# Two sparse graph-attention layers over 4096 nodes: both halves of the weights in one stationary operand, the output projection inside the attention loop, and the adjacency words packed by the transposing matmuls

## The chip, the cores and the metric

The kernel runs on one NeuronCore of a Trainium2 chip. The metric is the device time of one execution in microseconds, lower is better. PE is TensorE, PEld its weight load, DVE VectorE, ACT ScalarE, POOL GpSimd, SP SyncE.

## What is computed

`x` is 4096 x 512, `adj` a 4096 x 4096 matrix of zeros and ones (about 0.4% ones, symmetric, with a full diagonal). Two layers follow each other:

```python
def _L0_gnn_ref(x, adj, W, a_origin, a_dst):
    mx = jnp.einsum('nf,hfd->hnd', x, W)
    s_i = jnp.einsum('hnd,hd->hn', mx, a_origin)
    t_j = jnp.einsum('hnd,hd->hn', mx, a_dst)
    logits = s_i[:, :, None] + t_j[:, None, :]
    masked = jnp.where(adj[None] > 0, logits, neg_inf)
    attn = jax.nn.softmax(masked, axis=-1)
    out_h = jnp.einsum('hij,hjd->hid', attn, mx)
    return jnp.transpose(out_h, (1, 0, 2)).reshape(N, H * D)

def _L1_gnn_ref(node_matrix, adjacency_matrix, Wks, Wqs, Wvs, Wo):
    q, k, v = (einsum of node_matrix with Wqs, Wks, Wvs)
    scores = jnp.einsum('hqk,hmk->hqm', q, k) * kd ** (-0.5)
    scores = scores + IDENTITY_BIAS * eye - MASK_VAL * (1.0 - adj)
    att = jax.nn.softmax(scores, axis=-1)
    return jnp.einsum('hqm,hmk,hko->qo', att, v, Wo)

h = jnp.maximum(_layernorm(x), 0.0);  x = x + _L0_gnn_ref(h, adj, ...)
h = jnp.maximum(_layernorm(x), 0.0);  x = x + _L1_gnn_ref(h, adj, ...)
```

There are 8 heads of 64 columns in both layers.

## The kernel before

Nodes are worked on in 32 tiles of 128. Five stages follow one another, each a block of its own with semaphores between its engines: the values of layer 0, `gat_attention` (layer 0's attention), `project` (queries, keys, values and the lists of keys of layer 1), `gathered_attention` (layer 1's attention) and `output_projection`. Exact arithmetic in 16 bits is got by splitting a float into a high and a low half, and multiplying both.

**`gat_attention`.** In layer 0 the softmax weight of a key does not depend on the query, so attention is one product of the 0/1 adjacency with exponentials times values (`emx`). For each tile of 128 rows `cast_rows` (DVE, L643) turns the 4096 floats of a row into bf16 zeros and ones; PE turns them over in four groups of eight 128 x 128 blocks (`turn`, L582, into the PSUM tile `psT` of bf16, two banks in turn); ACT copies a group to `colsT` (L624); and PE multiplies `colsT` with `emx` (L602, 32 matmuls of 260 columns for a group, 128 for a tile). Beside it PE multiplies each block with `powers` (L585, 10 columns), which packs the zeros and ones of the tile into 16-bit words and tells which key tiles are seen; DVE copies these from `psB` to `bits` and `seen` once for a tile (`read_words`, L650 and L651). PE turns tile t+1 group by group between the products of tile t. DVE's `finish` divides, adds the residual and takes the statistics of the row.

**`gathered_attention`.** `project` has made for each tile of 128 queries a list of 14 slots of 128 keys. Slots 0 to 5 serve the tile's first 64 queries, 9 to 13 the other 64, and 6 to 8 both. A slot with one half of the queries is a unit: 17 units for a tile (`UNITS`, `NU`). POOL gathers the key and value rows of a slot by an indirect DMA (L1736). For a slot PE turns the keys of eight heads (`turn`, L1772, 8 transposes), ACT keeps them (`keep`, L1834). For a unit PE makes the scores (`score`: one matmul of 512 columns that adds the mask, L1789, and 16 of 64 columns, L1792), ACT takes the exponential (`weigh`, L1841), DVE rounds it to f16 (`split`, L1921: the high half `phi`) and takes the rest (L1924: the low half `plo`). `phi` and `plo` are 128 queries wide: slots with one half have zeros for the other. For a slot, not a unit, PE then multiplies them as stationary operands with the values (`apply`, L1804 to L1806: three matmuls for a head, of 65, 64 and 65 columns: high by high with the column that sums, high by low, low by high). At the end of a tile ACT copies the sums out of PSUM, DVE takes the reciprocal and multiplies (`finish`, L1929 and L1933), and SP stores 128 x 512 floats to the DRAM tensor `att`.

The order on PE is written out by hand: at step u `score` of unit u+2, then `turn` of the slot four ahead if u begins a slot, then `apply` of the slot if u ends it. `score` waits until the exponential of three units ago has left its PSUM bank (`psS`, a ring of three), `apply` until DVE has made the low half. ACT and DVE follow the same numbering; DVE does the parts of the masks (`masks`, L1894, L1903, L1912, L1883) ahead of `split` at fixed steps.

**`output_projection`.** SP loads `att` and the residual `x1` back, four tiles at a time. For a tile PE turns the 128 x 512 floats (L2429, 4 transposes), ACT and DVE split them into halves (`atT`, L2418, L2449), PE multiplies with the halves of `Wo` (`split_matmuls`, L157, 12 matmuls of 512 columns), DVE adds the residual (L2460), and SP stores. A flag that DVE and POOL raise at the end of `gathered_attention` (`raise_flag`, L165 to L174) decides whether a slow, general path recomputes `att` before this stage; with these inputs it is not taken.

## Time and profile before

| | |
|---|---|
| median of 3 runs | 2170.5 us (2168.97 to 2171.15) |
| time of the profiled execution | 2170.1 us |
| its span in the trace | 2168.5 us |
| mean granted clock of PE | 0.967 of full speed |
| PE busy | 2000.2 us, 92% of the span, 33551 matmuls |
| DVE, ACT, POOL busy | 1305.1, 1086.6, 750.9 us |
| DRAM read and written | 396.49 and 52.50 MB |

The busy time of PE counts a matmul from its start to its end, and matmuls overlap; what one costs in a stream is the distance from its start to the next one's start, and that is read from the timeline.

### The profile page before, as it was taken

Reading aid. Unit: us, or ns where it says so; the run is one execution under the profiler, and the core shown is the slowest. Engines: PE = TensorE matmul, PEld = TensorE weight load, DVE = VectorE, ACT = ScalarE, POOL = GpSimd, SP = SyncE. Lnnn points to the kernel's source line nnn. Section 1 sums busy time; section 2 is a strip of 40 time slices with the busy share of each in tenths; the row PEclk is TensorE's granted clock in tenths of the full one; section 3 lists DMA queues with packets and bytes.
Section 4 is the critical chain, followed back from the end, with each engine's and each line's share of the span. In section 5 each row is a group of like instructions: output and inputs, shape, how many; then the busy total and the mean of one; then the engine's idle time right before and its main releaser. Section 6 shows DMA issues by size and latency. Waiting matters only on the chain. (4 is left out here: it accounts for less than half of the span.)

```text
span 2168.5 us, 83511 instructions
## 1 busy us (share of the span) xinstructions
PE 2000.2 (92%) x33551; PEld 1614.8 (74%) x33551; DVE 1305.1 (60%) x2535; ACT 1086.6 (50%) x1532; POOL 750.9 (35%) x753
## 2 busy tenths in 40 slices
PE   3896999999999598988969999999999999999698
PEld 1455888888888343444548999999999999999554
DVE  4654333333332358777747777777777777777544
ACT  2662222222222333222147888888888888888411
POOL 1000000000000005999955555555555555555100
PEclk9998999999999799999979999999999999999899
DMA  5005444434441462232279999999999999999384
GB/s 179 0 0 214 149 177 157 145 145 169 168 147 68 109 170 83 86 110 84 74 258 303 311 313 314 318 322 322 317 317 315 310 315 314 317 319 322 112 293 155
DMA packets 170311, 450.08 MB, mean 208 GB/s; under 512 B 58803, under 2 KB 62900, under 8 KB 166134
## 3 DMA queue, kind: packets, MB, share of 16 engines
q0 software_dynamic: 64912, 266.50, 36.1%
q1 hardware_dynamic: 100998, 119.64, 17.2%
q10 hardware_dynamic: 4320, 62.92, 7.6%
q8 instruction: 45, 0.74, 0.1%
q14 instruction: 36, 0.29, 0.0%
HBM read 396.49 MB, written 52.50 MB: 207 GB/s over the span
## 5 line engine op out<-in xcount | busy, mean ns | idle before, releaser
L1736 POOL DMA_INDIRECT gt_kv<-key_value_rows,all_key_at x448 | 477.4, 1066 | 442.9 <-PE gt_psO L1806 421.1
L602 PE MATMUL ga_psO<-l_emx,ga_colsT 128*128 128x260 f16 x4096 | 473.9, 273 | 0.0
L1834 ACT ACTIVATE gt_kT<-gt_psK 128x1024 f16<-128x1024 f16 x448 | 456.0, 1018 | 14.6 <-PE gt_psK L1772 14.5
L602 PEld LDWEIGHTS ga_psO<-l_emx,ga_colsT 128*128 128x128 bf16 x4096 | 386.7, 97 | 54.7
L1924 DVE TENSOR_TENSOR gt_plo<-gt_e,gt_phi 128x512 f16<-128x512 f32 x544 | 376.7, 692 | 80.4 <-DVE gt_phi L1921 9.7
L1841 ACT ACTIVATE gt_e<-gt_psS 128x512 f32<-128x512 f32 x544 | 325.5, 598 | 182.0 <-PE gt_psS L1792 181.2
L1804 PE MATMUL gt_psO<-gt_kv,gt_phi 128*128 128x65 f16 x3584 | 376.2, 193 | 3.2 <-DVE gt_plo L1924 0.9
L1792 PEld LDWEIGHTS gt_psS<-gt_q,gt_kT 128*128 128x128 f16 x8704 | 328.3, 98 | 65.9 <-issue 1.8
L1805 PE MATMUL gt_psO<-gt_kv,gt_phi 128*128 128x64 f16 x3584 | 376.6, 195 | 0.8 <-issue 0.8
L1806 PE MATMUL gt_psO<-gt_kv,gt_plo 128*128 128x65 f16 x3584 | 375.2, 192 | 0.4 <-issue 0.4
L1792 PE MATMUL gt_psS<-gt_q,gt_kT 128*128 128x64 f16 x8704 | 343.6, 193 | 0.6 <-issue 0.6
L1804 PEld LDWEIGHTS gt_psO<-gt_kv,gt_phi 128*128 128x128 f16 x3584 | 334.2, 96 | 8.1 <-issue 6.1
L1806 PEld LDWEIGHTS gt_psO<-gt_kv,gt_plo 128*128 128x128 f16 x3584 | 333.4, 99 | 0.9 <-issue 0.9
L1805 PEld LDWEIGHTS gt_psO<-gt_kv,gt_phi 128*128 128x128 f16 x3584 | 333.2, 97 | 0.5 <-issue 0.5
L624 ACT ACTIVATE ga_colsT<-ga_psT 128x1024 bf16<-128x1024 bf16 x128 | 131.0, 1024 | 403.5 <-PE ga_psT L582 403.5
L1921 DVE CAST gt_phi<-gt_e 128x512 f16<-128x512 f32 x544 | 233.9, 430 | 115.2 <-PE gt_psO L1806 93.0
L1336 POOL TENSOR_SCALAR pj_hot<-all_slot_of,pj_slot 128x128 f16<-128x128 f16 x264 | 261.1, 1014 | 103.7 <-DVE pj_slot L1575 103.7
L1772 PE MATMUL gt_psK<-all_ident,gt_kv 128*128 128x128 f16 x3584 | 275.6, 220 | 13.8 <-DMA gt_kv<-key_value_rows,all_key_at 13.8
L174 POOL PARTITION_ALL_REDUCE ga_bad<-ga_bad x1 | 0.4, 386 | 670.6 <-DVE ga_bad L166 670.6
L1772 PEld LDWEIGHTS gt_psK<-all_ident,gt_kv 128*128 128x128 f16 x3584 | 208.9, 98 | 14.6 <-issue 14.6
L1789 PE MATMUL gt_psS<-gt_mask,all_mask_ident 128*128 128x512 f16 x544 | 206.2, 379 | 5.0 <-issue 3.4
L157 PE MATMUL pj_psP<-pj_w,pj_hT 128*128 128x512 f16 x780 | 179.6, 385 | 1.5 <-DVE pj_hT L1492 1.5
(194 smaller groups left out, 2024.4 us busy)
## 6 DMA issues: line engine op xcount, KB each, us to landing
ga_rows<-in_adj ACTq DMA_DIRECT2D x30, 2048.0 KB, 7.6
key_value_rows<-pj_row SPq DMA_DIRECT2D x32, 514.0 KB, 3.1
gt_q<-query_tiles SPq DMA_DIRECT2D x128, 128.0 KB
l0v_xm<-in_x SPq DMA_DIRECT2D x8, 1024.0 KB
ga_xt<-in_x SPq DMA_DIRECT2D x32, 256.0 KB
x<-ga_x SPq DMA_DIRECT2D x32, 256.0 KB
pj_h<-x SPq DMA_DIRECT2D x8, 1024.0 KB
query_tiles<-pj_query SPq DMA_DIRECT2D x64, 128.0 KB, 2.5
```

Of the source, the lines that this page charges most:

```text
L602: mm = nc.tensor.matmul(psO[:, k, b, 0:sh.GC], colsT[:, k, j * P:(j + 1) * P], emx[:, j, q, b * sh.GC:(b + 1) * sh.GC], start=j == 0 and q ...
L1336: eq = nc.gpsimd.tensor_scalar(hot_of(T)[:, j, :], c.slot_of[:], slot[:, T, j:j + 1], None, ALU.is_equal)
L1736: nc.gpsimd.indirect_dma_start(out=kv[:, j, :], out_offset=None, in_=rowD, in_offset=bass.IndirectOffsetOnAxis(ap=key_at[:, T, j:j + 1], a ...
L1772: tr = nc.tensor.transpose(psK[:, j % 2, h * P:(h + 1) * P], kv[:, j, h * P:(h + 1) * P], c.ident16[:])
L1792: mm = nc.tensor.matmul(psS[:, par, h, :], kT[:, j % KEYS, h * P:(h + 1) * P], q[:, half, h, part, :], start=False, stop=part == 1, skip_g ...
L1804: nc.tensor.matmul(to, phi[:, buf, h, :], kv[:, j, v0:v0 + OC], start=j == 0 and h % HB == 0, stop=False, skip_group_check=True)
L1805: nc.tensor.matmul(to[:, 0:dh], phi[:, buf, h, :], kv[:, j, v0 + OC:v0 + VC], start=False, stop=False, skip_group_check=True)
L1806: mm = nc.tensor.matmul(to, plo[:, buf, h, :], kv[:, j, v0:v0 + OC], start=False, stop=j == SL - 1, skip_group_check=True)
L1834: nc.scalar.activation(kT[:, j % KEYS, :], psK[:, j % 2, :], ACT.Copy).then_inc(keys_ready, 1)
L1841: nc.scalar.activation(e[:, par], psS[:, par], ACT.Exp, scale=scale / W_SCALE).then_inc(exp_done, 1)
L1921: nc.vector.tensor_copy(phi[:, buf, :, qs], e[:, par]).then_inc(hi_done, 1)
L1924: nc.vector.tensor_tensor(plo[:, buf, :, qs], e[:, par], phi[:, buf, :, qs], ALU.subtract).then_inc(lo_done, 1)
```

## The change

**Layer 0.** The identity and `powers` stand side by side in one constant, `turner`, of 128 + 10 columns. One ordinary matmul for a block (138 columns, into f32 PSUM) replaces the transpose and the matmul with `powers`. Three blocks fit in a bank, so a group has six blocks in two banks, the sixth group of a tile two blocks in one, and there are six groups for a tile. ACT copies the 128 columns of each block, DVE reads words and marks from the same banks (three instructions for a group) after ACT has, and PE may write a pair of banks again only when DVE has read it (`words_read`). `cast_rows` is done group by group too.

**Layer 1.** High and low exponentials of a unit's 64 queries lie side by side in one operand of 128 columns (`weight`, a ring of 6 units). `apply` is done for a unit with two matmuls for a head (65 and 64 columns), and rows 0 to 63 of the result hold the high half's product, 64 to 127 the low half's. Each half of the queries has its own two banks (`psO`), so ACT copies 64 rows x 520 columns (`copy`) and DVE adds the other 64 rows (`add`), for each half once in a tile. The zeros, and the DVE instructions that set them, are gone. `psS` is a ring of two banks.

**Output projection.** It is done in the loop for the tile before: PE turns the normalised rows at steps 7 and 9 (`turn_att`, 2 transposes of f32 each, into bank 1 of `psK`), ACT and DVE split them (`att_high`, `att_low`, 256 columns each time), PE multiplies at step 12 into bank 0 of `psS` (`project`), DVE adds the residual (`finish`), SP loads the residual and stores the result. The store of `att` is gone. `output_projection` runs only when the flag is raised. The loops of this stage have one tile for a turn, where they had two.

Layer 0, with the table of groups, `turn`, the copy and `read_words`:

```diff
-    NG = NT // TG
     BW = sh.BW
     WC = BW + 2
-    assert NG == 4
+    TC = P + WC
+    IN_BANK = 512 // TC
+    TG = 2 * IN_BANK
+    NG = -(-NT // TG)
+    assert NG % 2 == 0
...
+        def group(g):
+
+            return g * TG, min(NT, g * TG + TG)
+
+        def turned_tiles(g, c0, c1):
+
+            n = group(g)[1] - group(g)[0]
+            banks = -(-n // IN_BANK)
+            each = n // banks
+            return psT[:, g % 2, 0:banks, 0:each * TC].rearrange("p b (m c) -> p b m c", c=TC)[:, :, :, c0:c1]
...
             def turn(t, k, g):
-                if g == 0:
-                    pe.wait_ge(cast, t + 1)
-                    pe.wait_ge(words_read, t + 1)
-                pe.wait_ge(cols_ready, NG * t + g + 1)
+                pe.wait_ge(cast, NG * t + g + 1)
+                pe.wait_ge(words_read, NG * t + g + 1)
                 pe.sem_inc(waited, 1)
-                for j in range(TG):
-                    last = nc.tensor.transpose(psT[:, g % 2, j * P:(j + 1) * P], rows01[:, k, (g * TG + j) * P:(g * TG + j + 1) * P], c.ident_bf[:])
+                a, b = group(g)
+                for j in range(a, b):
+                    m = j - a
+                    last = nc.tensor.matmul(psT[:, g % 2, m // IN_BANK, m % IN_BANK * TC:(m % IN_BANK + 1) * TC], rows01[:, k, j * P:(j + 1) * P], c.turner[:],
+                                            start=m % IN_BANK == 0, stop=m % IN_BANK == IN_BANK - 1 or j == b - 1, skip_group_check=True)
                 last.then_inc(turned, 1)
-                for j in range(g * TG, (g + 1) * TG):
-                    last = nc.tensor.matmul(psB[:, k, j * WC:(j + 1) * WC], rows01[:, k, j * P:(j + 1) * P], c.powers[:],
-                                            start=j == 0, stop=j == NT - 1, skip_group_check=True)
...
-                    nc.scalar.activation(colsT[:, k, g * TG * P:(g + 1) * TG * P], psT[:, g % 2, 0:TG * P], ACT.Copy).then_inc(cols_ready, 1)
+                    a, b = group(g)
+                    nc.scalar.activation(by_bank(colsT[:, k, a * P:b * P].rearrange("p (j c) -> p j c", c=P), g, b - a), turned_tiles(g, 0, P), ACT.Copy).then_inc(cols_ready, 1)
...
-            def read_words(t, k):
-
-                dve.wait_ge(worded, NG * t + NG)
+                cols = slice(group(g)[0] * P, group(g)[1] * P)
+                nc.vector.tensor_scalar(rows01[:, k, cols], rows[:, k, cols], 0.0, None, ALU.is_gt).then_inc(cast, 1)
+
+            def read_words(t, g):
+
+                dve.wait_ge(cols_ready, NG * t + g + 1 + 2)
                 dve.sem_inc(waited, 1)
-                of = psB[:, k, 0:NT * WC].rearrange("p (n w) -> p n w", w=WC)
-                nc.vector.tensor_copy(bits[:, :, ds(t * BW, BW)], of[:, :, 0:BW])
-                nc.vector.tensor_scalar(seen[:, ds(t, 1)].rearrange("p o a n -> p (o n) a"), of[:, :, BW:WC], 0.0, None, ALU.is_gt).then_inc(words_read, 1)
+                a, b = group(g)
+                nc.vector.tensor_copy(by_bank(bits[:, a:b, ds(t * BW, BW)], g, b - a), turned_tiles(g, P, P + BW))
+                for z in range(2):
+                    last = nc.vector.tensor_scalar(by_bank(seen[:, ds(t, 1), z, a:b].rearrange("p o n -> p n o"), g, b - a), turned_tiles(g, P + BW + z, P + BW + z + 1), 0.0, None, ALU.is_gt)
+                last.then_inc(words_read, 1)
...
-                        read_words(t + 1, 1 - k)
+                    for g in range(NG):
+                        if not (last and k == 1):
+                            read_words(t + 1, g)
+                        if not last:
+                            cast_rows(t + 2, k, g)
                     finish(t, k)
```

Layer 1, with the banks and rings, and PE's side:

```diff
-        psS = s.ps("psS", [P, RING, H, HQ])
-        psO = s.ps("psO", [P, 2, 512])
+        psS = s.ps("psS", [P, 2, H, HQ])
+        psO = s.ps("psO", [P, 2, 2, 512])
 
...
+            def turn_att(T, part):
+                if part == 0:
+                    pe.wait_ge(att_ready, T)
+                    pe.wait_ge(keys_ready, T * SL if isinstance(T, int) and T == NT else T * SL + 10)
+                else:
+                    pe.wait_ge(att_lo, 2 * T + 1)
+                to = psK[:, 1, 0:2 * AC].bitcast(F32)
+                pe.sem_inc(waited, 1)
+                for m in range(AC // P):
+                    tr = nc.tensor.transpose(to[:, m * P:(m + 1) * P], att[:, part * AC + m * P:part * AC + (m + 1) * P], c.ident[:])
+                tr.then_inc(att_turned, 1)
...
+                    pe.wait_ge(keys_ready, T * SL + j + 1)
+                if u == 15 and not plain:
+                    pe.wait_ge(y_ready, T)
+                elif begun:
+                    pe.wait_ge(exp_done, T * NU + u - (0 if u == 14 else 1))
...
-            def apply(T, j):
-                pe.wait_ge(lo_done, T * NU + ENDS[j] + 3)
-                if j == 0:
-                    pe.wait_ge(o_copied, T + 1)
+            def project(T):
+                pe.wait_ge(att_lo, 2 * T + 2)
+                pe.wait_ge(exp_done, T * NU if isinstance(T, int) and T == NT else T * NU + PROJECT + 1)
                 pe.sem_inc(waited, 1)
-                buf = buffer(j)
+                split_matmuls(nc, psS[:, 0].rearrange("p h q -> p (h q)"), [(attT[:, :, j * P:(j + 1) * P], wo16[:, j]) for j in range(D // P)]).then_inc(projected, 1)
+
+            def apply(T, u, first):
+                j, half = UNITS[u]
+                pe.wait_ge(lo_done, T * NU + u + 1)
+                if u == FIRST[half] and not first:
+                    pe.wait_ge(summed[half], T)
+                pe.sem_inc(waited, 1)
                 for h in range(H):
-                    to = psO[:, h // HB, (h % HB) * OC:(h % HB + 1) * OC]
+                    to = psO[:, half, h // HB, (h % HB) * OC:(h % HB + 1) * OC]
                     v0 = sh.VO + h * VC
-                    nc.tensor.matmul(to, phi[:, buf, h, :], kv[:, j, v0:v0 + OC], start=j == 0 and h % HB == 0, stop=False, skip_group_check=True)
-                    nc.tensor.matmul(to[:, 0:dh], phi[:, buf, h, :], kv[:, j, v0 + OC:v0 + VC], start=False, stop=False, skip_group_check=True)
-                    mm = nc.tensor.matmul(to, plo[:, buf, h, :], kv[:, j, v0:v0 + OC], start=False, stop=j == SL - 1, skip_group_check=True)
+                    of = weight[:, u % WEIGHTS, h].rearrange("p a q -> p (a q)")
+                    nc.tensor.matmul(to, of, kv[:, j, v0:v0 + OC], start=u == FIRST[half] and h % HB == 0, stop=False, skip_group_check=True)
+                    mm = nc.tensor.matmul(to[:, 0:dh], of, kv[:, j, v0 + OC:v0 + VC], start=False, stop=u == LAST[half], skip_group_check=True)
                 mm.then_inc(applied, 1)
...
+            def step(T, first, last):
                 for u in range(NU):
-                    j = UNITS[u][0]
-                    if exists(last, u + AHEAD):
-                        score(*later(T, u))
-                    if u == BEGINS[j] and not (last and j + TURN_AHEAD >= SL):
-                        turn(*later_tile(T, j))
-                    if u == ENDS[j]:
-                        apply(T, j)
+                    if u == PROJECT and not first:
+                        project(T)
+                    if not last or u + AHEAD < NU:
+                        score(*later(T, u), plain=first)
+                    if u in AT_TURN:
+                        if not first:
+                            turn_att(T, AT_TURN.index(u))
+                    elif u in BEGINS:
+                        k, j = turn_of_step(u, T)
+                        if not (last and j < TURN_AHEAD):
+                            turn(k, j)
+                    apply(T, u, first)
```

ACT's and DVE's side, and the call:

```diff
+            def copy(T, half):
+
+                act.wait_ge(applied, T * NU + LAST[half] + 1)
+                act.sem_inc(waited, 1)
+                rows = slice(half * HQ, half * HQ + HQ)
+                nc.scalar.activation(o[rows].rearrange("p (b h) c -> p b (h c)", b=2), psO[rows, half, :, 0:HB * OC], ACT.Copy).then_inc(copied, 1)
...
+            def add(T, half):
+
+                dve.wait_ge(copied, 2 * T + half + 1)
+                dve.sem_inc(waited, 1)
+                rows, others = slice(half * HQ, half * HQ + HQ), slice(HQ - half * HQ, P - half * HQ)
+                nc.vector.tensor_tensor(total[rows].rearrange("p (b h) c -> p b (h c)", b=2), psO[others, half, :, 0:HB * OC],
+                                        o[rows].rearrange("p (b h) c -> p b (h c)", b=2), ALU.add).then_inc(summed[half], 1)
...
             def finish(T):
-                dve.wait_ge(o_copied, T + 2)
...
+                dve.wait_ge(projected, T + 1)
+                dve.wait_ge(x_in, 16 * T + 16)
+                dve.wait_ge(y_out, 16 * T + 16)
...
-        output_projection(nc, sh, wo16, x1D, d, out, c)
+            output_projection(nc, sh, wo16, x1D, d, out, c)
```

The built programs show how the instructions stand. PE, layer 0, one group of a tile in the loop. Before (`ga_psT` takes the transposes, `ga_psB` the packed words, `ga_psO` the attention):

```order
L582 MATMUL ga_psT<-all_ident_bf,ga_rows 128x128 x8
L585 MATMUL ga_psB<-all_powers,ga_rows 128x10 x8
L602 MATMUL ga_psO<-l_emx,ga_colsT 128x260 x32
L579 REGISTER_ALU
L582 MATMUL ga_psT<-all_ident_bf,ga_rows 128x128 x8
```

and changed, with the short sixth group first:

```order
L598 MATMUL ga_psT<-all_turner,ga_rows 128x138 x2
L608 REGISTER_ALU
L615 MATMUL ga_psO<-l_emx,ga_colsT 128x260 x8
L592 ISA
L598 MATMUL ga_psT<-all_turner,ga_rows 128x138 x6
L615 MATMUL ga_psO<-l_emx,ga_colsT 128x260 x24
```

The matmuls with `powers` are gone, the turning ones are 10 columns wider, and there are six groups of 24, 24, 24, 24, 24 and 8 products where there were four of 32.

PE, layer 1, the last tile's place around step 12. Before:

```order
L1804 MATMUL gt_psO<-gt_kv,gt_phi 128x65
L1805 MATMUL gt_psO<-gt_kv,gt_phi 128x64
L1806 MATMUL gt_psO<-gt_kv,gt_plo 128x65
L1789 MATMUL gt_psS<-gt_mask,all_mask_ident 128x512
L1792 MATMUL gt_psS<-gt_q,gt_kT 128x64 x16
```

and changed, in the loop:

```order
L1884 MATMUL gt_psO<-gt_kv,gt_weight 128x65
L1885 MATMUL gt_psO<-gt_kv,gt_weight 128x64
L1869 REGISTER_ALU
L1870 REGISTER_ALU
L158 MATMUL gt_psS<-all_wo,gt_attT 128x512 x12
L1859 REGISTER_ALU
L1862 MATMUL gt_psS<-gt_mask,all_mask_ident 128x512
L1865 MATMUL gt_psS<-gt_q,gt_kT 128x64 x16
L1832 MATMUL gt_psK<-all_ident,gt_kv 128x128 x8
```

The three matmuls for a head have become two, and the 12 of the projection stand between one unit's product and the next score.

DVE, layer 1, the last tile, steps 7 and 8 before:

```order
L1903 TENSOR_SCALAR gt_mask<-gt_word 128x5x64
L1921 CAST gt_phi<-gt_e 128x8x64
L1924 TENSOR_TENSOR gt_plo<-gt_e,gt_phi 128x8x64
L1912 TENSOR_TENSOR gt_mask<-gt_mask,gt_own 128x64
L1921 CAST gt_phi<-gt_e 128x8x64
```

and steps 8 to 12 changed:

```order
L2006 TENSOR_TENSOR gt_mask<-gt_mask,gt_own 128x64
L2043 TENSOR_TENSOR gt_attT<-gt_psK,gt_attT 128x256
L2018 TENSOR_TENSOR gt_weight<-gt_e,gt_weight 128x8x64
L2013 CAST gt_weight<-gt_e 128x8x64
L2018 TENSOR_TENSOR gt_weight<-gt_e,gt_weight 128x8x64
L2013 CAST gt_weight<-gt_e 128x8x64
L2043 TENSOR_TENSOR gt_attT<-gt_psK,gt_attT 128x256
L2018 TENSOR_TENSOR gt_weight<-gt_e,gt_weight 128x8x64
L2013 CAST gt_weight<-gt_e 128x8x64
L2018 TENSOR_TENSOR gt_weight<-gt_e,gt_weight 128x8x64
L2050 SCALAR_TENSOR_TENSOR gt_y<-gt_psS,gt_xt 128x512
```

What stood ahead of a unit's two instructions now stands between them, and the low halves of the attention rows and the last addition have come in between units.

## Rows read from the trace of the kernel before

**Rows 1.** Windows by stage: from:to, us; PE, PEld, DVE, ACT, POOL busy; clock, DMA, GB/s

```profile
183.00:730.00 547.00, 538.69 (x6144) 479.91 (x6144) 181.50 (x293) 130.96 (x128) 1.15 (x2) 0.99 0.40 147
...
1120.00:2045.00 925.00, 915.96 (x23537) 843.24 (x23534) 719.27 (x1595) 738.21 (x1053) 463.95 (x434) 1.00 0.91 307
2045.00:2168.00 123.00, 99.68 (x512) 53.51 (x512) 45.46 (x68) 19.11 (x32) 0.38 (x1) 0.90 0.60 208
```

**Rows 2.** The chain that ended last, in the output projection: start us, us, what

```profile
2099.36 0.44 PE op_psT L2429 x4
2099.79 2.59 PE op_psY L157 x12
```

**Rows 3.** Timeline of PE in layer 0: start us, us, engine, line, operation

```profile
452.50 0.61 PE L582 MATMUL ga_psT<-all_ident_bf,ga_rows 128*128 128x128 bf16 x8
452.95 0.34 PE L585 MATMUL ga_psB<-all_powers,ga_rows 128*128 128x10 bf16 x8
453.15 3.71 PE L602 MATMUL ga_psO<-l_emx,ga_colsT 128*128 128x260 f16 x32
456.69 0.61 PE L582 MATMUL ga_psT<-all_ident_bf,ga_rows 128*128 128x128 bf16 x8
```

**Rows 4.** The exponential on ACT (groups by line): busy us, mean ns, idle before, releaser

```profile
L1841 ACT ACTIVATE gt_e<-gt_psS 128x512 f32<-128x512 f32 x544 | 325.5, 598 | 182.0 <-PE gt_psS L1792 181.2 <-issue 0.8
```

**Rows 5.** Timeline of DVE in layer 1: the reciprocal of two tiles in succession

```profile
1500.31 0.20 DVE L1929 RECIPROCAL gt_oinv<-gt_o 128x8 f32 x1
...
1528.98 0.20 DVE L1929 RECIPROCAL gt_oinv<-gt_o 128x8 f32 x1
```

**Rows 6.** Timeline at the start of layer 0's attention

```profile
185.77 2.29 DVE L643 TENSOR_SCALAR ga_rows<-ga_rows 128x4096 bf16<-128x4096 f32 x1 [2.61 <-DMA ga_rows<-in_adj]
...
188.97 3.71 PE L602 MATMUL ga_psO<-l_emx,ga_colsT 128*128 128x260 f16 x32
```

**Rows 7.** Timeline of PE in layer 1, one slot with one unit

```profile
1501.57 0.61 PE L1772 MATMUL gt_psK<-all_ident,gt_kv 128*128 128x128 f16 x8
1502.02 0.19 PE L1804 MATMUL gt_psO<-gt_kv,gt_phi 128*128 128x65 f16 x1
...
1502.76 0.38 PE L1789 MATMUL gt_psS<-gt_mask,all_mask_ident 128*128 128x512 f16 x1
1502.97 0.63 PE L1792 MATMUL gt_psS<-gt_q,gt_kT 128*128 128x64 f16 x16
1503.44 0.61 PE L1772 MATMUL gt_psK<-all_ident,gt_kv 128*128 128x128 f16 x8
```

**Rows 8.** The same, after the second unit of a slot that has two

```profile
1514.12 0.63 PE L1792 MATMUL gt_psS<-gt_q,gt_kT 128*128 128x64 f16 x16
1514.81 0.19 PE L1804 MATMUL gt_psO<-gt_kv,gt_phi 128*128 128x65 f16 x1
```

**Rows 9.** Timeline of DVE in layer 1, one unit and what follows it

```profile
1512.05 0.43 DVE L1921 CAST gt_phi<-gt_e 128x512 f16<-128x512 f32 x1 [0.27 <-ACT gt_e L1841]
1512.63 0.69 DVE L1924 TENSOR_TENSOR gt_plo<-gt_e,gt_phi 128x512 f16<-128x512 f32 x1 [0.15 <-DVE gt_phi L1921]
1513.24 0.26 DVE L1903 TENSOR_SCALAR gt_mask<-gt_word 128x320 f16<-128x320 uint16 x1
```

**Rows 10.** Busy time in 100 us of layer 1 (windows, columns as in rows 1)

```profile
1500.00:1600.00 100.00, 99.81 (x2577) 92.08 (x2575) 78.48 (x175) 80.66 (x116) 52.37 (x50) 1.00 0.94 323
```

**Rows 11.** The gather's DMA: count, median us from issue to landing

```profile
gt_kv<-key_value_rows,all_key_at POOLq DMA_INDIRECT x448, 6.2
```

**Rows 12.** Timeline from the last tile of layer 1 to the output projection

```profile
2043.39 0.20 DVE L1929 RECIPROCAL gt_oinv<-gt_o 128x8 f32<-128x8 f32 x1 [1.89 <-ACT gt_o L1854]
...
2044.38 0.28 DVE L1976 TENSOR_SCALAR gt_good<-gt_oinv 128x256 f32<-128x256 f32 x1
...
2046.70 0.14 DVE L168 CAST all_flag<-gt_bad 1x1 int32<-1x1 f32 x1 [0.55 <-POOL gt_bad L174]
2055.67 0.41 SPq L2400 DMA_DIRECT2D op_at<-att  x1
```

326 lines of the change are left out of this document (199 added, 127 removed).

## The prediction

> **What bounds the kernel now.** I read the windows view by stage first. In layer 0's attention PE is busy for 538.69 of 547 us, in layer 1's for 915.96 of 925 us, both at granted clock 0.99 to 1.00; DVE is busy for a third and three quarters of these stages, ACT for a quarter and four fifths [rows 1]. So a stage lasts as long as PE's instructions take, and since matmuls overlap I price them by start to start in the timeline, not by duration. The chain of waits runs back from the end through the output projection's matmuls [rows 2]: 123 us after layer 1 in which nothing but that projection is done [rows 1].
>
> **Layer 0.** A group now costs 0.45 us for 8 transposes (452.50 to 452.95), 0.20 us for 8 matmuls with `powers`, 3.54 us for 32 products: 4.19 us, 16.76 us for a tile [rows 3]. A transpose is 55.6 ns for 128 columns, a `powers` matmul 25 ns for 10, a product 110.6 ns for 260. Between 128 and 260 columns a column costs 0.417 ns, so the 138-column matmul should take 59.8 ns. A tile's turning is then 32 x 59.8 = 1.91 us in place of 32 x (55.6 + 25) = 2.58 us: 0.66 us less, over 31 tiles in the loop **-20.6 us**. Bounds: no gain (0) if the new hand-over eats it, and 25 ns x 32 x 32 = -25.6 us if the wider matmul cost no more than a transpose.
>
> The hand-over is new: PE may write a pair of banks again only after ACT's copy and DVE's three reads. The shortest time between uses is from the fourth index (g=4) of a tile to g=0 of the next: 24 products 2.65 us, 2 matmuls 0.12, 8 products 0.88, together 3.65 us. Against it stand ACT's copy of 768 elements (about 0.8 us; 512 take 0.60 [rows 4]), three small DVE instructions (about 0.2 us each, as the reciprocal of 8 elements [rows 5]) and two semaphores: about 1.7 us. DVE's `finish` is not in this gap, since the reads of g=5 stand ahead of it. Covered. If DVE were 2 us late there, each tile would lose what is over.
>
> At the start there is no cover. The first products started at 188.97, when the second tile's cast (185.77, 2.29 us) was done [rows 6]. Now DVE reads the first tile's words only after all casts of both tiles, so groups 2 to 5 of tile 0 and the first of tile 1 wait for banks, in a chain of copy and reads of about 1.3 us each for two groups in turn: I put the first products 4 us later, **+4** (bounds 0 and +6). Layer 0 in sum: **-16.6 us**.
>
> **Layer 1, the loop.** One slot with one unit costs on PE: turn 0.45 us (1501.57 to 1502.02), apply 0.74 (24 matmuls of 30.5 ns), mask 0.21, scores 0.47: 1.87 us [rows 7]. A tile has 14 slots and 17 units: 14 x 1.19 + 17 x 0.68 = 28.2 us. Between two tiles' reciprocals lie 28.67 us [rows 5]; the missing half microsecond lies where PE waits at slots with two units, as between 1514.12 + 0.47 and 1514.81, 0.22 us [rows 8]: there both units' halves are needed at once and DVE, at 0.58 + 0.61 us for a unit [rows 9], is the slower one.
>
> Changed, a tile has 17 applies of 16 matmuls, 16 x 30.5 = 0.488 us: 8.30 us in place of 14 x 0.74 = 10.4. I take the row's 30.5 ns, since the shapes stay 128 x 65 and 128 x 64 (bounds: 29 and 31 ns, +-0.4 us for a tile). The projection adds per tile 4 f32 transposes, 0.44 us, and 12 matmuls of 512, 2.59 us [rows 2]: 3.03 us. In sum 28.2 - 2.1 + 3.03 = 29.1 us. The wait at slots with two units goes, since `apply` needs one unit's halves only. What is late next: `turn_att(1)` at step 9 shares a bank with `turn_att(0)` at step 7, and must wait for score 9, `att_high`, the cast of unit 10 and `att_low`. Counted from the start of step 7, `att_low(0)` is done at about 3.8 us (score of unit 10 ends at 2.1, exponential 0.6, cast 0.4, 256 elements 0.4, semaphores) and PE is there at 3.7. So 0.1 to 0.3 us a tile. I take **29.4 us** (bounds 29.1 and 30.5), +0.75 us for 31 tiles = +23. Tile 0 has no projection: 26.3, -2.3. Loop: **+21 us**.
>
> Why nothing else shows. DVE: 78.48 us of 100 busy [rows 10] is 22.5 us a tile. New are two adds of 520 elements (0.70 each, by the 0.69 of 512 [rows 9]), two lows of 256 (at most 0.69, about 0.42 each) and the last addition (0.69): 2.9 us, to 25.4 of 29.4. ACT: 80.66 [rows 10] is 23.1 us a tile, plus about 0.4 for two copies of 520 in place of two of 260, and 2 x 0.4 for `att_high`: 24.3. The two-bank ring of scores asks that the exponential of unit u is done when score u+2 begins: 2.5 us for something that takes 0.9. The projection writes the bank that score 15 wants next; before that stand score 14, a turn and an apply, 1.6 us, and `finish` takes 0.9. The sum at a tile's end is no longer one copy behind the last slot: each half of the queries has its own banks and several units to be emptied.
>
> DMA: the share is 0.94 at 323 GB/s [rows 10], and a tile now loads 256 KB more and stores as much as before: 9.5 MB in 29.4 us is 324 GB/s. A gather lands 6.2 us after its issue [rows 11], and is wanted ten slots after its buffer is free, 20 us. Covered.
>
> The rows show that a DVE instruction of 0.69 us is followed by the next after 0.61 [rows 9], so 0.08 us overlap. The two adds start in the other half of the partitions, and I count no cost for that. The Trainium skill, in "VectorE: DVE Perf Modes", "Two Vector instructions with no wait between them", holds an instruction back until all earlier ones are finished where its input or output starts in another group of 32 partitions than the last. By that rule four overlaps a tile would be lost, 0.3 us on DVE; on the path that would be 31 x 0.3 = 10 us, and beside 4 us of slack it is nothing. It raises a little the chance of the DVE rival below.
>
> **The end.** Now 125.1 us pass from the last reciprocal (2043.39) to the end of the span (2168.5) [rows 12]. Changed: add 0.7 (the one copy is as long as two were), reciprocal and product to 1.7 (2044.38 plus 0.7), two rounds of transpose, high, low at 1.35, project 2.8, `finish` 0.9: 8.1 us to the last store's issue. The tests and the flag take 2.5 us more (2044.38 to 2046.84), then the block's end and the branch: it was 8.8 us to the next stage's first DMA (2055.67), of which I keep 7 to 9. The last store lands beside that. Together 18 to 20 us: **-106 us** (bounds -109 and -102).
>
> **Sum.** -16.6 + 21 - 106 = -101.6 on 2170.1 us, the profiled execution, which is 0.4 us under the median of 2170.5: 2068.5 and 2069.
>
> **Rivals.**
> A. *DVE becomes the bound in the dense stretch.* Steps 0 to 5 and 12 to 16 have an add or the product between the two halves, and every unit needs 1.2 to 1.8 us of DVE against PE's 1.62. For it: DVE makes PE wait now at the double slots [rows 8]. Against it: the sum, 25.4 of 29.4, and mask work that stands between high and low hides the 0.15 us that `low` waits for `high` [rows 9]. With 1 to 1.5 us a tile lost: +31 to +46, 2100 to 2115. Chance 12%.
> B. *Layer 0 gives nothing*, as the bank hand-over stalls PE by 0.1 us or more in each of 6 groups. For: each pair has three engines in turn. Against: 3.65 against 1.7 us. The time would be 2069 + 20 = 2089. Chance 8%.
> C. *Slower than before: the projection's hand-overs are exposed.* In each tile PE waits for `att_ready`, `att_low` twice, and `y_ready` after the bank. If nothing covered them, each would cost an ACT and a DVE instruction with semaphores, 1.3 to 1.5 us, and the cast queued ahead of it 0.6: 4 x 2 = 8 us, 31 tiles +248, so 2310. It decides from 3.3 us a tile (101.6 / 31), that is where four waits average 0.8 us. Against: they stand one or two steps of 1.4 to 1.6 us apart from their makers. Chance 2%.
> D. *The new loop costs no more than the sum of its matmuls*, and the tail is short: 29.1 a tile, -9, tail -108: 2057. Chance 13%.
> That the change doesn't do what it says is excluded by the order of instructions.
>
> **Numbers.** My case has 65%, and lies within 2058 to 2085 with its bounds. The range, 2052 to 2100, takes in D, B and the lower end of A. About 0.2% (4 us) is what a measurement can tell from no change. Faster 0.97, the same 0.01, slower 0.02.
>
> **What would show it.** Layer 0: start to start of the 6 matmuls of a group at 0.36 us, a tile at 16.1 us, PE idle below 1%. Layer 1: apply of a unit 0.49 us, the 12 matmuls 2.59 us, a tile 29.4 us, a wait at the second `turn_att` of 0.1 to 0.3 us, none before score 15. The end: 18 to 20 us from the last reciprocal's place. Wrong would be: groups on PE that wait for `gt_weight` or `gt_attT` for over 1 us a tile, `ga_psT` matmuls that wait for words, or a lower granted clock than 0.99 in either loop.

## The result, and the profile after

The changed kernel takes 2115.1 us (median of 4 runs, 2114.2 to 2116.1) against 2170.2 us before: ratio 0.9744, 95% interval 0.9728 to 0.9759. The forecast was 2069 us with a range of 2052 to 2100, so the sign was right and the gain of 55 us is little over half of the 101.6 us forecast. The profiled execution has a span of 2112.7 us.

The forecast was made by stages, so I read the stages first. These are the first and the last start of layer 0's products and of layer 1's applies on PE, before and after (groups by source line):

```profile
L602 PE MATMUL ga_psO<-l_emx,ga_colsT x4096: 271/273/274, 189.0 to 722.4; 128*128 128x260 f16 x196
L1804 PE MATMUL gt_psO<-gt_kv,gt_phi x3584: 190/193/262, 1124.3 to 2042.3; 128*128 128x65 f16 x200
```

The same two groups after:

```profile
L615 PE MATMUL ga_psO<-l_emx,ga_colsT x4096: 272/273/423, 195.0 to 709.1; 128*128 128x260 f16 x196
L1884 PE MATMUL gt_psO<-gt_kv,gt_weight x4352: 190/193/262, 1109.5 to 2088.9; 128*128 128x65 f16 x198
```

| stretch | before, us | after, us | difference | forecast |
|---|---|---|---|---|
| to layer 0's last product | 722.4 | 709.1 | -13.3 | -16.6 |
| from there to the first apply | 401.9 | 400.4 | -1.5 | 0 |
| first apply to last apply | 918.0 | 979.4 | +61.4 | +21 |
| last apply to the end of the span | 126.2 | 23.8 | -102.4 | -106 |
| sum | 2168.5 | 2112.7 | -55.8 | -101.6 |

So 40 of the 46 us that are missing lie in the loop of layer 1. The chain that ended last shows its rhythm: one projection in each tile (start, us, what).

```profile
1437.99 2.59 PE gt_psS L158 x12
1468.46 2.59 PE gt_psS L158 x12
1498.93 2.59 PE gt_psS L158 x12
1529.39 2.59 PE gt_psS L158 x12
```

A tile takes 30.47 us, where 29.4 was forecast and 28.67 was the time before [rows 5]. From 1499 to 1529 the timeline of PE gives what it consists of, start to start. First, a slot with one unit, from a turn to the next mask (the loop's common case), and one of the two places in question, step 9 with its second `turn_att`:

```profile
1501.57 0.63 PE L1865 MATMUL gt_psS<-gt_q,gt_kT 128*128 128x64 f16 x16
1502.04 0.61 PE L1832 MATMUL gt_psK<-all_ident,gt_kv 128*128 128x128 f16 x8
...
1502.97 0.19 PE L1885 MATMUL gt_psO<-gt_kv,gt_weight 128*128 128x64 f16 x1
1503.00 0.38 PE L1862 MATMUL gt_psS<-gt_mask,all_mask_ident 128*128 128x512 f16 x1
...
1524.70 0.63 PE L1865 MATMUL gt_psS<-gt_q,gt_kT 128*128 128x64 f16 x16
1525.63 0.41 PE L1844 MATMUL gt_psK<-all_ident,gt_att 128*128 128x128 f32 x2 [0.29 <-DVE gt_attT L2043]
```

Turn to mask is 0.96 us, the turn 0.45 of it, so 16 applies take 0.514 us, 32.1 ns each, and not 30.5. With the medians of the distances in the loop (apply 0.514, mask 0.216, scores 0.466, turn 0.447, a `turn_att` 0.25, projection 2.59) the pure work of a tile is 17 x (0.514 + 0.216 + 0.466) + 14 x 0.447 + 2 x 0.25 + 2.59 = 29.68 us, and 0.79 us are waits. The scores of step 9 last 0.93 us from start to start in place of 0.47: that is a wait of 0.46 us, and the releaser in brackets is DVE's `att_low` (L2043). A second one stands ahead of the scores of unit 5: here PE's apply of step 3 runs from 1514.05 and takes 0.78 us, 0.27 too much. What ACT did at that time:

```profile
1512.32 0.60 ACT L1924 ACTIVATE gt_e<-gt_psS 128x512 f32<-128x512 f32 x1
1512.94 0.60 ACT L1931 ACTIVATE gt_o<-gt_psO 64x520 f32<-64x520 f32 x1
1513.56 1.02 ACT L1917 ACTIVATE gt_kT<-gt_psK 128x1024 f16<-128x1024 f16 x1
1514.48 0.59 ACT L1924 ACTIVATE gt_e<-gt_psS 128x512 f32<-128x512 f32 x1
```

The copy of the last tile's second sum (L1931) stands ahead of the copy that keeps the transposed keys (L1917), which ends at 1514.58, and the scores that need these keys start behind it. The wait at slots with two units [rows 8] is gone, as forecast.

Layer 0 goes as forecast, tile for tile: six matmuls in 0.36 us, and 16.10 us for a tile (453.45 to 469.55).

```profile
453.45 0.52 PE L598 MATMUL ga_psT<-all_turner,ga_rows 128*128 128x138 bf16 x6
453.81 2.82 PE L615 MATMUL ga_psO<-l_emx,ga_colsT 128*128 128x260 f16 x24
456.47 0.52 PE L598 MATMUL ga_psT<-all_turner,ga_rows 128*128 128x138 bf16 x6
```

The end in DVE's timeline (the projection on PE is the idle of 4.37 us):

```profile
2089.98 0.69 DVE L2025 TENSOR_TENSOR gt_total<-gt_psO,gt_o 64x520 f32<-64x520 f32 x1 [1.69 <-ACT gt_o L1931]
2090.82 0.20 DVE L2031 RECIPROCAL gt_oinv<-gt_total 128x8 f32<-128x8 f32 x1
...
2100.00 0.69 DVE L2050 SCALAR_TENSOR_TENSOR gt_y<-gt_psS,gt_xt 128x512 f32<-128x512 f32 x1 [4.37 <-PE gt_psS L158]
...
2102.93 0.14 DVE L169 CAST all_flag<-gt_bad 1x1 int32<-1x1 f32 x1 [0.55 <-POOL gt_bad L175]
```

### The profile page after: what moved, and what is told of

It reads as the page before. It is cut to its first block and busy times, and to the rows that moved or that the text cites. A ratio compares the mean times of both kernels' runs of the same rounds, so it can differ in the third digit from the quotient of the medians.

```text
span 2112.7 us, 79640 instructions
## 1 busy us (share of the span) xinstructions
PE 1930.5 (91%) x30479; PEld 1543.7 (73%) x30479; DVE 1404.7 (66%) x3299; ACT 1118.5 (53%) x1628; POOL 727.5 (34%) x754
## 5 line engine op out<-in xcount | busy, mean ns | idle before, releaser
L1784 POOL DMA_INDIRECT gt_kv<-key_value_rows,all_key_at x448 | 453.4, 1012 | 522.7 <-PE gt_psO L1885 511.9
L615 PE MATMUL ga_psO<-l_emx,ga_colsT 128*128 128x260 f16 x4096 | 484.1, 273 | 0.0
L1917 ACT ACTIVATE gt_kT<-gt_psK 128x1024 f16<-128x1024 f16 x448 | 457.4, 1021 | 14.6 <-PE gt_psK L1832 13.7
L2018 DVE TENSOR_TENSOR gt_weight<-gt_e,gt_weight 128x512 f16<-128x512 f32 x544 | 374.1, 688 | 3.9
L1884 PE MATMUL gt_psO<-gt_kv,gt_weight 128*128 128x65 f16 x4352 | 352.9, 194 | 1.8 <-DVE gt_weight L2018 1.6
L1885 PE MATMUL gt_psO<-gt_kv,gt_weight 128*128 128x64 f16 x4352 | 353.5, 194 | 0.0
L638 ACT ACTIVATE ga_colsT<-ga_psT 128x768 bf16<-128x768 f32 x192 | 141.7, 740 | 381.7 <-PE ga_psT L598 319.9
L2013 DVE CAST gt_weight<-gt_e 128x512 f16<-128x512 f32 x544 | 232.2, 427 | 160.2 <-ACT gt_e L1924 120.2
L1884 PEld LDWEIGHTS gt_psO<-gt_kv,gt_weight 128*128 128x128 f16 x4352 | 312.9, 98 | 2.1 <-issue 2.1
L1885 PEld LDWEIGHTS gt_psO<-gt_kv,gt_weight 128*128 128x128 f16 x4352 | 300.6, 98 | 0.7
L666 DVE CAST adj_bits<-ga_psT 128x48 f32 (+1 forms) x192 | 38.7, 201 | 240.2 <-ACT ga_colsT L638 229.7
L158 PEld LDWEIGHTS pj_psP<-pj_w,pj_hT 128*128 128x128 f16 x780 | 76.1, 99 | 92.5 <-issue 6.5
```

The costliest lines, as they stand in the source:

```text
L158: mm = nc.tensor.matmul(out, a[:, p], b[:, q], start=not begun and j == 0 and k == 0, stop=j == n - 1 and k == 2)
L615: mm = nc.tensor.matmul(psO[:, k, b, 0:sh.GC], colsT[:, k, j * P:(j + 1) * P], emx[:, j, q, b * sh.GC:(b + 1) * sh.GC], start=j == 0 and q ...
L1784: nc.gpsimd.indirect_dma_start(out=kv[:, j, :], out_offset=None, in_=rowD, in_offset=bass.IndirectOffsetOnAxis(ap=key_at[:, T, j:j + 1], a ...
L1884: nc.tensor.matmul(to, of, kv[:, j, v0:v0 + OC], start=u == FIRST[half] and h % HB == 0, stop=False, skip_group_check=True)
L1885: mm = nc.tensor.matmul(to[:, 0:dh], of, kv[:, j, v0 + OC:v0 + VC], start=False, stop=u == LAST[half], skip_group_check=True)
L1917: nc.scalar.activation(kT[:, j % KEYS, :], psK[:, key_bank(j), :], ACT.Copy).then_inc(keys_ready, 1)
```

## The experiments

Times are medians, or single runs where that is said, and `after` is 2115.1. The theory that I set against the forecast's own: the loop is longer by three things that can be separated, a wait for `att_low`, a copy in the wrong place on ACT, and a dearer apply; and moving the projection gains nothing. Its rival was the gathers' DMA traffic, 0.91 of 16 engines busy through the loop.

**l0_old: layer 0 as before.** `gat_attention` is the one of the kernel before, the rest is changed.

> Layer 0's attention as before, the rest changed. If the gain of layer 0 is what the two traces show (first to last product 533.4 us before, 514.1 us changed, of which 6 us are given back by the later start), this run is 13 us longer than the changed kernel: 2128 us. If layer 0's packing is not worth that (the stages shift for another reason), it stays at 2115.

Measured 2128.9 us (ratio 0.9815, 0.9799 to 0.9832), 13.8 more than `after`. Layer 0's part is thus worth about 14 us, which agrees with the -13.3 of the table.

**proj_out: the projection as a stage of its own again.**

```diff
-                    if u == PROJECT and not first:
-                        project(T)
...
+        output_projection(nc, sh, wo16, x1D, d, out, c)
```

> Layer 1 with high and low halves in one operand, but the output projection in its own stage after the loop, as before. Theory 1 (PE's own instructions and the two waits set the loop): a tile loses 2.59 + 0.50 us of projection and 0.46 us of wait before the second turn of the attention rows, so 30.47 - 3.55 = 26.9 us; the end grows from 23.7 to about 126 us; sum 2115 - 110 + 102 = 2107 us, so the move of the projection into the loop is worth nothing or costs some us. Theory 2 (the gathers' DMA sets the loop, share about 0.9): the tile stays above 28.5 us, and the run takes 2155 us or more.

Measured 2110.5 us (0.9724, 0.9708 to 0.9740), 4.6 less than `after`, though the two intervals touch. A tile takes 27.01 us by the reciprocals of its DVE (1479.96, 1506.97, 1533.99), so the projection inside costs 3.46 us a tile, 31 x 3.46 = 107 us, to save the 102 us at the end. The move that the forecast priced as the largest gain pays for itself and no more.

**no_gather: keys gathered for tile 0 alone** (later tiles use tile 0's keys and mask bits, and the tests on the reciprocals are replaced by ones).

> Keys and values are gathered for the first tile alone, later tiles use them again (with the first tile's mask words), and the test of the sums is replaced by ones; outputs are those of other keys. Theory 1: in the steady loop a tile stays at 30.47 us within 0.1, with the waits of 0.46 us (second turn of the attention rows) and 0.27 us (score of unit 5) unchanged; the first two tiles, which now lose about 8 us before turns, lose under 2 us, so 2107 us in all. Theory 2 (DMA sets the loop): a tile falls to 29.7 us or less, and the run takes 2085 us or less.

One run, 2103.2 us. DMA is busy for 0.11 instead of 0.91 through the loop, and a tile still takes 30.46 us (projections at 1521.45 and 1551.91), with the same wait for `att_low` (waits of PE: us in total, times, longest):

```profile
PE gt_psK L1842 <- DVE gt_attT L2041: 8.5, 29, 0.3
```

The steady loop is thus not bounded by DMA, and the rival falls. Yet 12 us are gained, 4 more than theory 1 said, and they lie elsewhere: first to last apply takes 970.3 us in place of 979.4, and the end 1.7 less. Of the 9.1 us, 7.5 lie between the first apply and the first projection, which stands in tile 1 (54.0 us against 46.5), and 1.6 between the projections of the last two turns (31.9 us against 30.3). In the changed kernel PE stops within a group of scores of tile 0:

```profile
1125.61 0.25 PE L1865 MATMUL gt_psS<-gt_q,gt_kT 128*128 128x64 f16 x3
1127.40 0.54 PE L1865 MATMUL gt_psS<-gt_q,gt_kT 128*128 128x64 f16 x13 [1.54 <-issue]
```

Nothing in the program stands between the third and the fourth matmul of that group. There are five such idles of 0.9 to 1.5 us (the waits of PE from 1095 to 1170), two in tile 0, up to 1127.4 and 1139.2, and three in tile 1, up to 1145.3, 1151.5 and 1157.4:

```profile
PE gt_psS L1865 <- issue: 6.1, 5, 1.5
```

Each begins 0.8 to 1.5 us after the start of a packet of the DMA queue of instructions (1125.1, 1136.8, 1142.9, 1149.3, 1155.0). This queue moves 11 packets from 1110 to 1180, as new code is reached, and none from 1180 to 2060. Without the gathers it moves 11 too, and none of the five idles is there; one of 0.8 us ahead of the first apply is in both runs.

**turn_late.**

```diff
-                    if u in AT_TURN:
+                    if u == AT_TURN[0]:
                         if not first:
-                            turn_att(T, AT_TURN.index(u))
+                            turn_att(T, 0)
...
                     apply(T, u, first)
+                    if u == AT_TURN[1] and not first:
+                        turn_att(T, 1)
```

> The only edit: on PE the second turn_att of step 9 stands after apply(9) instead of ahead of it. Theory 1 (the loop's 0.46 us idle ahead of the second turn_att, 1524.70 to 1525.63 in the trace of the changed kernel, is a wait for att_low(0), and PE has work that could fill it): the idle goes, a tile falls from 30.47 to 30.0 us, 31 tiles give -14 us, so 2101 (2099 to 2103). Theory 2 (the wait only moves, since DVE is late all through the tile): the tile stays at 30.3 to 30.5 us and the time at 2110 to 2116.

Measured 2104.1 us (0.9689, 0.9676 to 0.9703): -11, not -14. The tile is 30.15 us. The wait of 0.46 us is gone, but the mask matmul that now stands directly behind the two f32 transposes starts 0.14 us late (the pair takes 0.39 us from start to start, where it took 0.25 ahead of an apply):

```profile
1526.21 0.42 PE L1844 MATMUL gt_psK<-all_ident,gt_att 128*128 128x128 f32 x2
1526.60 0.38 PE L1862 MATMUL gt_psS<-gt_mask,all_mask_ident 128*128 128x512 f16 x1
```

Why is open. No ACT or DVE instruction that it needs ends there, and the f32 transposes alone don't explain it: in the kernel before, four of them are followed by a matmul of 512 columns after 0.44 us [rows 2].

**copy_late.** On ACT at step 1, `copy(T - 1, 1)` stands behind `keep(k, j)`.

> The only edit: on ACT the copy of the last tile's second sum, at step 1, stands behind the keep of that step instead of ahead of it. Theory 1 (the 0.27 us idle ahead of the scores of unit 5 is caused by that copy, which makes every keep and so the transposed keys late until the slack is regained): the idle goes, a tile is 30.2 us, -8 us, so 2107 (2105 to 2110). Theory 2 (it comes from the add on DVE or from the gathers): no change, 2113 to 2116. If the sum's copy now comes late for the add, a new wait of up to 0.3 us a tile would take the gain back: 2115 or more.

Measured 2109.4 us (0.9719, 0.9705 to 0.9732): -5.7. The tile is 30.28 us; of the 0.27 us 0.07 stay. Theory 1 holds, at three quarters of its price.

**ga_start.** DVE at the start of layer 0:

```diff
-            for t in range(2):
-                for g in range(NG):
-                    cast_rows(t, t, g, True)
+            for g in range(NG):
+                cast_rows(0, 0, g, True)
             for g in range(NG):
                 read_words(0, g)
+            for g in range(NG):
+                cast_rows(1, 1, g, True)
```

> The only edit: at the start of layer 0 DVE casts the first tile, reads its words, and only then casts the second. Theory 1 (the first products are late because the words' reads stand behind both casts): the first product comes 4 to 5 us earlier (190 to 191 us in place of 194.95), the rest is as it was: 2110.5 (2109 to 2112.5). Theory 2 (the start is bound by the loads of the adjacency rows, and PE catches up anyway): 2114 to 2116.

Measured 2113.9 us (0.9738, 0.9724 to 0.9751), -1.2, which is within what a measurement can tell from nothing. The first product comes at 192.7, 2.3 us earlier, but the last at 708.2, 0.9 earlier. Two things stand against the new order. The second tile's cast is now the late one (the turn of tile 1 waits 2.04 us for it), and all 24 products of the first group run at half clock:

```profile
192.09 0.85 PE L598 MATMUL ga_psT<-all_turner,ga_rows 128*128 128x138 bf16 x6 [2.04 <-DVE ga_rows L659]
192.73 5.29 PE L615 MATMUL ga_psO<-l_emx,ga_colsT 128*128 128x260 f16 x24
```

The granted clock rises from 0.50 to 1.00 at 197.8 here and at 197.2 in `after`, where the group starts at 195.03: the 24 products take 5.49 us here, 4.09 there and 3.02 at full clock. So 1.4 of the 2.3 us are lost again. This expectation missed.

**all_three: the three edits together.**

> The three edits together: second turn_att after apply(9), copy behind keep, first tile's words read ahead of the second tile's cast. Theory 1 (three separate losses): a tile is 29.75 us and the sum is -14 -8 -4.5 = -26.5 us, so 2088.5 (2085 to 2093). Theory 2 (the two waits in the loop have one cause, a late DVE or ACT, and removing one removes or feeds the other): -14 to -18 us, so 2097 to 2101.

Measured 2098.1 us (0.9663, 0.9650 to 0.9676). The number lies in the range of theory 2, but its mechanism, one common cause, does not hold: -17.0 is near the sum of the three parts as measured (-11.0 - 5.7 - 1.2 = -17.9), and the tile is shorter by 0.52 us, where the two edits of the loop alone gave 0.32 and 0.20. Each is a loss of its own, and the -26.5 of theory 1 was too high since each part was. The chain gives a tile of 29.95 us:

```profile
1464.01 2.59 PE gt_psS L158 x12
1493.96 2.59 PE gt_psS L158 x12
1523.91 2.59 PE gt_psS L158 x12
```

It is pure work of 29.68, 0.14 behind the f32 transposes, and 0.14 in two small waits. This is the fastest version.

**out_best: proj_out with the copy and the start mended.**

> proj_out (projection as a stage of its own behind the loop) with ACT's copy behind keep and the first tile's words read ahead of the second tile's cast. Theory 1: the copy gives 31 x 0.2 = 6.4 us as in copy_late, the start 1 us: 2103 (2101 to 2106), still 5 us above all_three's 2098.1, since there the projection's 2.59 us per tile cost the same but its transposes and loads no longer stand exposed. Theory 2 (outside is cheaper also with the waits mended): below 2098.

Measured 2103.6 us (0.9697, 0.9684 to 0.9711), as expected, 5.4 us above `all_three`. With the waits mended the projection inside costs 29.95 - 26.81 = 3.14 us a tile, 97 us, and saves 102: the small loss of `after` against `proj_out` has become a small gain.

**apply24: a third matmul of 65 columns for each head and unit** (its result is added to the sums, which become too large).

```diff
                     nc.tensor.matmul(to, of, kv[:, j, v0:v0 + OC], ...)
+                    nc.tensor.matmul(to, of, kv[:, j, v0:v0 + OC], start=False, stop=False, skip_group_check=True)
```

> One more matmul of 65 columns for each head and unit (the high and low halves by the high values once more, so the sums are too large), 24 in a group for 16. If a matmul costs 29.4 ns and each group 0.044 us beside, the group takes 0.75 us and a tile 4.0 us more (34.5 us). If there is no cost by the group and each matmul takes 32.2 ns, the group takes 0.77 us and a tile 4.4 us more. If instead a group costs 0.07 us and a matmul 27.9 ns, the group takes 0.74 us.

One run, 2395.3 us: +280, where all three readings of the expectation, at 4.0 to 4.4 us a tile, had half of that at most. The price of the apply itself is plain: a unit's 24 matmuls last 0.75 us (1492.54 to 1493.29), so 8 more cost 0.238 us, 29.8 ns each, and 17 x 32 x 0.238 = 129 us. The other 150 us are something new. From projection to projection 16 tiles take 43.4 to 46.2 us and the others 34.2 to 35.6. In the chain that ended last:

```profile
1495.80 5.91 issue
1501.71 0.59 PE gt_psS L1862
1502.30 0.85 PE gt_psS L1865 x16
1503.15 0.85 PE gt_psK L1832 x8
...
1528.31 2.54 PE gt_psS L158 x11
...
1540.73 6.64 issue
1547.36 0.58 PE gt_psS L1862
...
1571.82 2.54 PE gt_psS L158 x11
1606.01 2.59 PE gt_psS L158 x12
```

In the long ones PE waits for 6 to 7.5 us at the turn of the loop, for nothing that the trace names (the waits of PE from 1150 to 2300):

```profile
PE gt_psS L1862 <- issue: 107.0, 16, 7.5
```

Afterwards its matmuls take twice as long for some 6 us: granted clock 0.55 from 1501.7 to 1508, and 0.93 from 1500 to 1600, where it was 1.00. The table of DMA queues says what moved (packets, MB, share of 16 engines). In the changed kernel the queue of instructions shows:

```profile
q8 instruction: 44, 0.72, 0.1%
```

With the third matmul it shows:

```profile
q8 instruction: 192, 3.15, 0.6%
```

So 148 more packets of instructions, and they stand at the long tiles: 8 or 9 beside each of the 16, and at most one beside a short one of the steady loop. The body of the loop was loaded anew there. A tile's body on PE has 689 matmuls after, and 825 with the third one (each with its weight load). Three kernels were to tell. (The counts that their expectations give for the bodies are 4 too high where the projection is inside, and the kernel before has 17 x 17 + 14 x 24 + 14 x 8 = 737, not 809. Its loop in layer 1 has one tile for a turn, as the changed one has; that it had two, as is said ahead of the prediction, is wrong.)

**out24: the third matmul, with the projection outside**: 809 matmuls in a body.

> apply24's third 65-column matmul per head and unit (its result is added to the sums, which are too large then) in the loop without the projection (as proj_out): 809 matmuls in a tile's body on PE, as many as the kernel before has, where apply24 had 829. Theory 1 (apply24's 7 us idle at the turn of each tile is the fetching of a loop body that has become too long): no such idle, each unit 0.753 in place of 0.515 us, 32 x 17 x 0.238 = 129 us on proj_out's 2110.5, less up to 10 us of waits that are filled: 2228 to 2241; instruction packets about 50. Theory 2 (the idle belongs to the third matmul itself, as by DVE or the accumulation): about 280 us on top, 2380 to 2400.

Measured 2230.7 us (1.0284, 1.0268 to 1.0300): theory 1, +120 on `proj_out`, 52 packets where `proj_out` has 50, none of them from 1190 to 2060, and a tile of 30.8 us.

**third14: the third matmul in 14 of 17 units (sums too large), the projection inside**: 801.

```diff
+                    if u < 14:
+                        nc.tensor.matmul(to, of, kv[:, j, v0:v0 + OC], start=False, stop=False, skip_group_check=True)
```

> The changed kernel with the third matmul (sums too large) in 14 of the 17 units of a tile, so that the body on PE has 693 + 112 = 805 matmuls, with the projection inside. Theory 1 (length of the loop body decides): no idle at the turn of a tile, 32 x 14 x 0.238 = 107 us on 2115, less up to 15 us of waits filled: 2207 to 2222; instruction packets about 44. Theory 2 (projection and longer applies together starve or delay something in each tile): over 2300.

One run, 2202.2 us, 5 under the lower end of theory 1, with 47 packets and an even tile of 33.33 us. 14 x 0.238 on 30.47 would be 33.80, so 0.47 us of waits were filled in each tile, 15 us as counted; where the 5 more come from wasn't followed. Theory 2 is out by 100 us.

**nogather24: the third matmul in all 17 units (64 columns), and no gathers**: 825, with no_gather's omissions.

> Gathers for tile 0 only (outputs are those of other keys, mask bits of tile 0, the last tests replaced by ones), and a third matmul of 64 columns in all 17 units (829 matmuls in the body). Theory 1 (the idle at the turn is instruction fetch, slowed by the gathers' traffic): instruction packets stay at about 190, the idle shrinks from 7 us to 1 to 4 us, 2103 + 130 + 31 x (1 to 4) = 2264 to 2357. Theory 2 (the idle is a wait for a gather): none, 2215 to 2235, packets about 44.

One run, 2417.2 us, above both ranges, and with more packets than either theory had. It is not a wait for a gather: there are none, and the idle of 4.5 us comes at every turn. The waits of PE from 1150 to 2300 have 28 of the 29:

```profile
PE gt_psS L1860 <- issue: 126.1, 28, 4.8
```

Its queue of instructions:

```profile
q8 instruction: 309, 5.06, 0.9%
```

There are 265 packets more than with a short body. The loop runs tiles 1 to 30 and so turns 29 times, which makes 9.1 packets a turn, and the distance of projections is 40.7 to 41.1 us 29 times. With the gathers' traffic the same load takes longer, 6.7 us of idle on average, but came in only 16 of the 29 turns, and 148 packets are 16 loads of 9.2. So the length of the body decides whether it can be loaded again, between 809 and 825 matmuls here, and in these two single runs traffic made the load longer. Why it is spared in the other 13 turns under traffic is open.

## Why the prediction was wrong

**Layer 0, by its steps right but for the start.** The 138-column matmul takes 59 to 60 ns as worked out, the hand-over is covered, and 31 tiles of -0.66 us are -20.5. The first product came 6.1 us later (188.97 to 195.03), at the upper bound of the step, where 4 was taken; ga_start's other order of DVE takes 2.3 us of it away, of which 0.9 is left at the last product. The forecast left out the clock: PE was busy for 4.17 of the 13 us from 181 to 194, the granted clock stayed at 0.50 until 197.2, and the first 24 products took 4.09 us in place of 3.02, 1.1 us more. In the kernel before it had risen at 187.2, ahead of the first product. -20.5 + 6.1 + 1.1 is the -13.3 of the stage. The clock of this stage, 0.97 from 183 to 730, is below the 0.99 that the prediction named as a sign of being wrong; from 197.2 on it is 1.00.

**The loop, wrong by 40 us.** This is the step that failed: +21 was forecast, +61.4 measured. Four terms of it missed:

- *The price of an apply.* I kept the row's 30.5 ns for shapes that stay the same. It is 32.1 ns, over my bound of 31: 17 x 0.026 = 0.44 us a tile, 14 us. Starts within a group are 32 to 33 ns apart all along, so it is no cost of beginning a group. The row's price was a mean over unlike distances: in the kernel before the starts of a head's three matmuls are followed by the next after 29, 33 and 29 ns (medians), in the changed one its two after 33 and 32, and with the third matmul of apply24 after 33, 29 and 32. Why one order of the same shapes is dearer than another is open.
- *The wait at the second `turn_att`.* Forecast 0.1 to 0.3 us, of which 0.3 went into the sum, measured 0.46. The place was right, and PE is there 3.77 us after the start of step 7, as forecast (3.7). `att_low` ends after 4.08 us (1521.40 to 1525.48) and not 3.8: an instruction of DVE on the masks (L2006) stands ahead of it that wasn't counted, and the score of unit 10 ends later than taken. turn_late takes the wait away, at -11 us.
- *The copy of the sum on ACT.* For ACT I had only a sum, 24.3 us busy of a tile's 29.4. The copy stands ahead of `keep` where the transposed keys are next, and 0.27 us are lost there in each tile, 8 us; copy_late took back 5.7. What was late next was asked for DVE and for the bank, and not for the transposed keys behind ACT's queue.
- *The code that is run for the first time.* I wrote 26.3 us for the first tile. First to last apply leaves 979.4 - 31 x 30.47 = 34.8 us. Without the gathers it leaves 26.0 by the same sum. So about 9 us come with the gathers: 7.5 in tiles 0 and 1, most of it the five idles of "issue" (6.1 us), and 1.6 in the last tile. Tile 0 and the last tile stand outside the loop, and tile 1 is its first turn, so all three are code that has to be loaded, and the packets of instructions come there and, from 1180 to 2060, nowhere. That the idles are this loading, held up by the gathers' traffic, fits the packet ahead of each of them and what nogather24 and apply24 show of the loop's turn; no run tests it by itself.

Three small ones are left: a wait of 0.07 us, the f32 transposes at 0.50 us in place of 0.44, and the sum itself, whose terms give 29.19 us where 29.1 was carried on. A tile is so 0.44 + 0.16 + 0.27 + 0.07 + 0.06 + 0.09, about 1.07 us, over the 29.4, and 31 x 1.07 + 8 = 41 us.

**DVE as the bound (rival A) did not come.** The time fell at the top of its range, 2115, but not by its mechanism: at the dense steps PE waits for ACT's copy, and for DVE only at `turn_att`. A right number for a rival is not evidence for it. The rule on which part of A's chance rested shows in the trace of after. A cast of 512 elements is followed by the next instruction 0.34 us after its start, but by an add, which reads the other half of the partitions, after 0.46; and behind a `low` the next instruction comes 0.61 us after its start, behind the add of the second half 0.73:

```profile
1516.71 0.43 DVE L2013 CAST gt_weight<-gt_e 128x512 f16<-128x512 f32 x1 [0.17 <-PE gt_psO L1885]
1517.17 0.69 DVE L2025 TENSOR_TENSOR gt_total<-gt_psO,gt_o 64x520 f32<-64x520 f32 x1
1517.90 0.69 DVE L2018 TENSOR_TENSOR gt_weight<-gt_e,gt_weight 128x512 f16<-128x512 f32 x1
1518.51 0.42 DVE L2013 CAST gt_weight<-gt_e 128x512 f16<-128x512 f32 x1
```

That agrees with the Trainium skill, "VectorE: DVE Perf Modes", "Two Vector instructions with no wait between them", by which a held instruction starts only when all earlier ones have finished. Here an overlap lost costs 0.12 us. Three are lost in a tile and not the four of the prediction (behind the add of the first half the next one starts after 0.62), 0.36 us on DVE. As forecast, nothing on the path shows it.

**Rivals B, C and D.** B is excluded by l0_old. C's wait was there, at 0.46 us a tile against the 3.3 from which it decides. D asked for 29.1 us of pure work; it is 29.68.

**The end, -102.4 for -106**, at the edge of its bounds. From the place of the last reciprocal, where the add now starts (2089.98), 22.7 us are left, not 18 to 20. I priced the projection at 2.8 us and a round of transpose, high and low at 1.35, from rows at full clock. Here the projection took 4.04 and each round 1.88, with 0.66 for its `turn_att`: PE idled from 2089.1 on, and the granted clock was 0.50 from 2091.7 to 2098.3. Behind the flag (2103.07) another 9.6 us pass, where 7 to 9 were taken:

```profile
2092.01 0.66 PE L1844 MATMUL gt_psK<-all_ident,gt_att 128*128 128x128 f32 x2 [2.90 <-DVE gt_att L2037]
2093.89 0.66 PE L1844 MATMUL gt_psK<-all_ident,gt_att 128*128 128x128 f32 x2 [1.22 <-DVE gt_attT L2043]
2095.77 4.04 PE L158 MATMUL gt_psS<-all_wo,gt_attT 128*128 128x512 f16 x12 [1.22 <-DVE gt_attT L2043]
```

**What each part is worth.** Packed halves with layer 0's part, the projection outside: -59.7 us (proj_out). Of these 14 are layer 0's, so packing gives about 46. Moving the projection in gives +4.6 as it was done, and about -5 with the waits mended.

## What to carry to other kernels

A stage at the end that keeps PE busy for 100 of 123 us [rows 1] isn't won back by moving it into a loop that PE bounds: only its idle and half-clock parts are, less the waits that it brings. Where an engine is busy for four fifths, its sum says nothing of the one place where an instruction stands ahead of another that the bound engine wants next: walk its queue at every inserted instruction. And count the instructions of a loop's body before something is added to it.
